# Per-batch normalisation in five attention stages of a four-layer decoder: where the affine step runs and when

**Trace summary.** How to read it: one execution, slowest core, us unless ns; L and a number is a source line. 1 busy time by engine, 2 the same in 40 slices (tenths; PEclk the granted TensorE clock), 3 DMA queues, 4 the chain that set the end, 5 groups by cost and what they waited for, 6 DMA issues and landing times. The chain is left out here.

```text
span 3406.7 us, 85314 instructions
## 1 busy us (share of the span) xinstructions
PE 2667.9 (78%) x32443; PEld 1898.6 (56%) x32443; DVE 2346.4 (69%) x7025; ACT 1990.7 (58%) x3785; POOL 1672.9 (49%) x1263
## 2 busy tenths in 40 slices
PE   1899999899749579798999999766646558768846
PEld 1677777656549456565455555444434348745546
DVE  6687778756649679766777667489863534569945
ACT  1688888756628548745555655455424615557747
POOL 3788888422268425400566556523321168805544
PEclk9999999999759779999999999877767859978958
DMA  4333333260013210000000000000016012300013
GB/s 136 66 60 62 61 60 61 35 215 2 11 57 80 68 69 2 2 1 1 2 3 3 2 3 3 2 7 22 19 62 197 4 50 68 101 25 15 2 35 103
DMA packets 103296, 151.49 MB, mean 44 GB/s; under 512 B 26266, under 2 KB 76524, under 8 KB 101756
## 3 DMA queue, kind: packets, MB, share of 16 engines
q1 hardware_dynamic: 91418, 122.93, 14.5%
q0 software_dynamic: 10912, 22.70, 2.0%
q10 hardware_dynamic: 562, 0.41, 0.1%
HBM read 81.20 MB, written 49.04 MB: 38 GB/s over the span
## 5 line engine op out<-in xcount | busy, mean ns | idle before, releaser
L551 DVE TENSOR_REDUCE MX<-banks 128x8 f32<-128x1152 f32 x128 | 173.8, 1357 | 92.6 <-PE banks L320 92.5
L2626 POOL TENSOR_TENSOR SM<-SM,RZ 128x1232 f32<-128x1232 f32 x64 | 143.9, 2249 | 159.4 <-DVE RZ L2668 159.4
L1886 POOL DMA_INDIRECT sorted_rows<-SRC,IDX x160 | 156.4, 978 | 129.3 <-DVE IDX L2015 82.8
L1899 POOL DMA_INDIRECT expert_results<-Y,DST x181 | 177.1, 978 | 82.8 <-DVE DST L2082 34.2
L1668 PE MATMUL banks<-XC,WR 128*128 128x128 f32 x1448 | 198.5, 282 | 0.8 <-ACT XC L1788 0.5
L1668 PEld LDWEIGHTS banks<-XC,WR 128*128 128x128 f32 x1448 | 181.5, 197 | 3.7 <-ACT XC L1788 2.9
L514 POOL TENSOR_TENSOR FL<-FL,sb_f_sin 128x1024 f32<-128x1024 f32 x60 | 142.2, 2369 | 82.2 <-DMA FL<-RAW 82.1
L2965 POOL TENSOR_TENSOR KQ<-T,EX 128x1024 f32<-128x1024 f32 x32 | 76.1, 2379 | 208.4 <-ACT EX L2946 208.4
L555 DVE TENSOR_TENSOR SM<-banks,MX 128x512 f32<-128x512 f32 x256 | 168.4, 679 | 0.0
L461 ACT COPY PT<-banks 128x1024 f32<-128x1024 f32 x128 | 128.4, 1003 | 54.3 <-PE banks L346 54.3
L2594 ACT COPY PT<-banks 128x1024 f32<-128x1024 f32 x128 | 129.0, 1008 | 45.1 <-PE banks L2515 44.5
(11 more groups left out here) (572 smaller groups left out, 8732.8 us busy)
## 6 DMA issues: line engine op xcount, KB each, us to landing
FL<-RAW SPq DMA_DIRECT2D x508, 64.0 KB, 2.3
sorted_rows<-in_zeros_dram SPq DMA_DIRECT2D x33, 528.0 KB, 20.7
XR<-sorted_rows SPq DMA_DIRECT2D x181, 66.0 KB, 1.9
SRC<-expert_results SPq DMA_DIRECT2D x16, 512.0 KB, 7.1
T<-s4d_k_dram SPq DMA_DIRECT2D x8, 1024.0 KB, 10.3
weight_region<-in_l_ffn__wall_dram SPq DMA_DIRECT2D x1, 4112.0 KB
film_dram<-F SPq DMA_DIRECT2D x8, 512.0 KB, 2.9
FO<-film_dram SPq DMA_DIRECT2D x8, 512.0 KB, 4.1
```

The lines of the kernel that those rows point to most:

```text
L551: nc.vector.tensor_reduce(MX[:, n % 2], sc, AXX, ALU.max).then_inc(s.mx, 1)
L1886: nc.gpsimd.indirect_dma_start(out=rows, out_offset=bass.IndirectOffsetOnAxis(ap=IDX[:, k, t:t + 1], axis=0), in_=SRC[:, t, k, :], in_offs ...
L1899: nc.gpsimd.indirect_dma_start(out=results, out_offset=bass.IndirectOffsetOnAxis(ap=DST[:, j % ST:j % ST + 1], axis=0), in_=Y[:, j % ST, : ...
L2626: nc.gpsimd.tensor_tensor(SM[:, t % 4], SM[:, t % 4], bc(RZ[:, t % 2, :].unsqueeze(2), [P, H, L]), ALU.mult).then_inc(s.nm, 1)
```

**Starting point.**

| | before |
|---|---|
| median of 3 runs | 3411.95 us (3410.8 to 3421.46) |
| profiled execution, its own time | 3408.48 us |
| its span | 3406.7 us |
| PE busy | 2667.9 us (78%) |
| DVE busy | 2346.4 us (69%) |
| ACT busy | 1990.7 us (58%) |
| POOL busy | 1672.9 us (49%) |
| granted PE clock, mean | 0.875 |

**Computes.**

```
def _layernorm(x, axis=-1, eps=1e-05):
    m = jnp.mean(x, axis=axis, keepdims=True)
    v = jnp.var(x, axis=axis, keepdims=True)
    return (x - m) / jnp.sqrt(v + eps)

# post-norm stages: x = _layernorm(x + attention(x))
#   layer 0 self-attention: 32 heads of 32, rotary, causal, 16 virtual keys
#   layer 0 cross-attention: 8 heads of 64
#   layer 1 and layer 3 cross-attention: 16 heads of 8
# layer 2 self-attention (gated linear attention) normalises its input first:
#   h = (x - mean) * rsqrt(var + eps) * w + b;  x = x + gla(h)
```

**Change tried.** In both stages of layer 0 the affine step becomes one GpSimd tensor_scalar per batch, (x - mean) * inverse, so that the shift on VectorE, the negated mean and the affine step on ScalarE are no longer there. In the 16-head cross-attention (two stages) the statistics and the affine step go batch by batch instead of by four, the affine step is the same GpSimd operation, the matmul that zeroed the output bank is replaced by start flags on the first products, and the last batch's softmax normalisation runs on VectorE. In the gated linear attention the affine steps of the input's normalisation stay on ScalarE but are listed one per batch, the statistics are listed a step earlier, and ScalarE makes the negated mean.

```diff
@@ -138,6 +138,23 @@
...
     return ins
+def pool_ln_apply_one(nc, pool, E, s, t, src, dst):
+    mv, rstd = E.ln_mv[t // GB][:, t % GB, :], E.ln_rstd[t // GB][:, t % GB:t % GB + 1]
+    pool.wait_ge(s.ln_rstd, t + 1)
+    return nc.gpsimd.tensor_scalar(dst, src, mv[:, 0:1], rstd, ALU.subtract, ALU.mult)
+def act_ln_inverse_one(nc, act, E, s, t):
+    mv = E.ln_mv[t // GB][:, t % GB, :]
+    std, rstd = E.ln_std[t // GB][:, t % GB:t % GB + 1], E.ln_rstd[t // GB][:, t % GB:t % GB + 1]
+    act.wait_ge(s.ln_var, t + 1)
+    nc.scalar.activation(std, mv[:, 1:2], ACT.Ln, bias=E.eps5[:]).then_inc(s.ln_std, 1)
+    act.wait_ge(s.ln_std, t + 1)
+    nc.scalar.activation(rstd, std, ACT.Exp, scale=-0.5).then_inc(s.ln_rstd, 1)
...
@@ -484,10 +501,7 @@
...
                     if n >= 2 * NR + 3 and n % NR == 3 and (n - 2 * NR - 3) // NR < NB:
-                        act_ln_rstd_one(nc, act, E, s, (n - 2 * NR - 3) // NR)
-                    if n >= 2 * NR + 5 and n % NR == 1:
-                        t = (n - 2 * NR - 5) // NR
-                        act_ln_apply_one(nc, act, E, s, t, E.x[:, t, :], E.x[:, t, :])
+                        act_ln_inverse_one(nc, act, E, s, (n - 2 * NR - 3) // NR)
...
@@ -516,6 +530,11 @@
...
                         nc.gpsimd.tensor_tensor(outs[a], outs[a], FL[:, q % 2, a].rearrange("p j (b q) -> p (j b) q", b=PB), ALU.add).then_inc(s.rot, 1)
+                    if q >= 11 and q % 2 == 1:
+                        t = (q - 11) // 2
+                        pool_ln_apply_one(nc, pool, E, s, t, E.x[:, t, :], E.x[:, t, :])
+                for t in range((NP * NR - 11 + 1) // 2, NB):
+                    pool_ln_apply_one(nc, pool, E, s, t, E.x[:, t, :], E.x[:, t, :])
...
@@ -598,8 +617,6 @@
...
                         dve_ln_stats_one(nc, dve, E, s, t, E.x[:, t, :])
-                    if n >= 2 * NR + 4 and n % NR == 0 and (n - 2 * NR - 4) // NR < NB:
-                        dve_ln_shift_one(nc, dve, E, s, (n - 2 * NR - 4) // NR)
...
@@ -800,9 +817,7 @@
...
                     if 5 <= i < NB + 5:
-                        act_ln_rstd_one(nc, act, E, s, i - 5)
-                    if i >= 7:
-                        act_ln_apply_one(nc, act, E, s, i - 7, XB[:, i - 7, :], E.x[:, i - 7, :])
+                        act_ln_inverse_one(nc, act, E, s, i - 5)
...
@@ -814,11 +829,14 @@
...
                 bias(0)
-                for t in range(NB):
-                    pool.wait_ge(s.rz, t + 1)
-                    nc.gpsimd.tensor_tensor(heads(t), heads(t), bc(RZ[:, t % 2, :].unsqueeze(2), [P, H, L]), ALU.mult).then_inc(s.nm, 1)
+                for t in range(NB + 5):
+                    if t < NB:
+                        pool.wait_ge(s.rz, t + 1)
+                        nc.gpsimd.tensor_tensor(heads(t), heads(t), bc(RZ[:, t % 2, :].unsqueeze(2), [P, H, L]), ALU.mult).then_inc(s.nm, 1)
                     if t % GB == 1 and t // GB + 1 < NG:
                         bias(t // GB + 1)
+                    if t >= 5:
+                        pool_ln_apply_one(nc, pool, E, s, t - 5, XB[:, t - 5, :], E.x[:, t - 5, :])
...
@@ -871,8 +889,6 @@
...
                         dve_ln_stats_one(nc, dve, E, s, i - 4, XB[:, i - 4, :])
-                    if 6 <= i < NB + 6:
-                        dve_ln_shift_one(nc, dve, E, s, i - 6)
                     for unit in due(i, 2):
...
@@ -2446,12 +2462,11 @@
...
     TAIL = 4 * L
-    with sublayer(nc, "xt_ps xt k_ps k kd v_ps v one q_ps q s_ps mx sub ex sm rz nm pt_ps pt z_ps zt o_ps rb res w_ld" + LN) as (s, ctx):
+    with sublayer(nc, "xt_ps xt k_ps k kd v_ps v one q_ps q s_ps mx sub ex sm rz nm nm_last pt_ps pt z_ps zt o_ps rb res w_ld" + LN) as (s, ctx):
         sb = E.scratch(ctx)
...
         MX = sb("MX", [P, 2, H]); SM = sb("SM", [P, 4, H, L]); PT = sb("PT", [P, 2, 4, 4, P])
-        ZERO = ctx.enter_context(nc.sbuf_tensor(f"zero_{nc.next_id()}", [1, P], BF16))
         SU = sb("SU", [P, 2, H]); RZ = sb("RZ", [P, 2, H]); ZT = sb("ZT", [P, 2, P])
...
@@ -2504,7 +2519,10 @@
...
                     if a == 0:
-                        pe.wait_ge(s.nm, t + 1)
+                        if t < NB - 1:
+                            pe.wait_ge(s.nm, t + 1)
+                        else:
+                            pe.wait_ge(s.nm_last, 1)
                     if 2 * t + a >= 1:
...
@@ -2523,10 +2541,9 @@
...
                             pe.wait_ge(s.zt, t)
-                        nc.tensor.matmul(z_bank, ZERO[:], ZERO[:], start=True, stop=False)
                     for q in (2 * a, 2 * a + 1):
                         for c in range(4):
-                            ins = nc.tensor.matmul(z_bank[32 * c:32 * (c + 1)], value_window(g, b, 4 * c + q), PT[:, t % 2, q, c, :], start=False, stop=q == 3)
+                            ins = nc.tensor.matmul(z_bank[32 * c:32 * (c + 1)], value_window(g, b, 4 * c + q), PT[:, t % 2, q, c, :], start=q == 0, stop=q == 3)
                     if a == 1:
...
@@ -2593,7 +2610,7 @@
...
-                for i in range(NB + 6):
+                for i in range(NB + 8):
                     t = i - 3
...
@@ -2610,16 +2627,12 @@
...
                         nc.scalar.activation(SM[:, i % 4], SM[:, i % 4], ACT.Exp, scale=float(D) ** -0.5).then_inc(s.ex, 1)
-                    if i >= 8 and (i - 8) % GB == 0:
-                        act_rstd(nc, act, E, s, (i - 8) // GB)
-                    if i >= 9 and (i - 9) % GB == 0:
-                        g = (i - 9) // GB
-                        act_ln_apply(nc, act, E, s, g, grp(XB, g), grp(E.x, g))
+                    if 6 <= i < NB + 6:
+                        act_ln_inverse_one(nc, act, E, s, i - 6)
...
             def _(pool):
-                nc.gpsimd.memset(VZ[:], 0.0)
-                nc.gpsimd.memset(ZERO[:], 0.0).then_inc(s.one, 1)
+                nc.gpsimd.memset(VZ[:], 0.0).then_inc(s.one, 1)
...
@@ -2635,8 +2648,11 @@
...
                 group(0)
-                for t in range(NB):
-                    normalise(t)
+                for t in range(NB + 6):
+                    if t < NB - 1:
+                        normalise(t)
+                    if t >= 6:
+                        pool_ln_apply_one(nc, pool, E, s, t - 6, XB[:, t - 6, :], E.x[:, t - 6, :])
                     if t % GB == 0 and t // GB + 1 < NG:
...
@@ -2683,18 +2699,19 @@
...
                         total(i - 1)
+                    if i == NB:
+                        t = i - 1
+                        dve.wait_ge(s.rz, t + 1)
+                        nc.vector.tensor_tensor(SM[:, t % 4], SM[:, t % 4], bc(RZ[:, t % 2, :].unsqueeze(2), [P, H, L]), ALU.mult).then_inc(s.nm_last, 1)
                     if 4 <= i < NB + 4:
...
                         nc.vector.tensor_tensor(XB[:, t, :], o_bank, XB[:, t, :], ALU.add).then_inc(s.res, 1)
-                    if i >= 7 and (i - 7) % GB == 0:
-                        g = (i - 7) // GB
-                        dve.wait_ge(s.res, GB * (g + 1))
-                        dve_ln_stats(nc, dve, E, s, g, grp(XB, g))
-                    if i >= 9 and (i - 9) % GB == 0:
-                        dve_ln_shift(nc, dve, E, s, (i - 9) // GB)
+                    if 5 <= i < NB + 5:
+                        dve.wait_ge(s.res, i - 4)
+                        dve_ln_stats_one(nc, dve, E, s, i - 5, XB[:, i - 5, :])
...
@@ -2710,15 +2727,23 @@
...
     CLIP = -math.log(1e6 - 1.0)
-    ORDER = [("st", 0), ("ap", 0), ("X", 0)]
+    ORDER = [("st", 0), ("rs", 0), ("nm", 0)] + [("xn", b) for b in range(GB)] + [("X", 0), ("st", 1)]
     for c in range(-2, B_ALL):
+        if (c + 6) % GB == 0 and (c + 6) // GB < NG:
+            ORDER += [("rs", (c + 6) // GB), ("nm", (c + 6) // GB)]
         for n, t in (("G", c + 2), ("QS", c), ("K1", c + 2), ("T1", c + 1), ("e", c + 2), ("K2", c + 2), ("T2", c + 1), ("l", c + 2), ("ES", c + 1),
-                     ("ss", c + 2), ("O", c), ("r", c + 2), ("DF", c + 1), ("V", c + 2), ("n", c + 2), ("SC", c + 1), ("OUT", c), ("rt", c + 2)):
+                     ("ss", c + 2), ("O", c), ("r", c + 2), ("DF", c + 1), ("xn", c + 6), ("V", c + 2), ("n", c + 2)):
             if 0 <= t < B_ALL:
                 ORDER.append((n, t))
-        for n, lead in (("st", 3), ("ap", 2), ("X", 1)):
-            if (c + 2 + lead) % GB == 0 and 0 < (c + 2 + lead) // GB < NG:
-                ORDER.append((n, (c + 2 + lead) // GB))
+        if (c + 7) % GB == 0 and 1 < (c + 7) // GB < NG:
+            ORDER.append(("st", (c + 7) // GB))
+        if 0 <= c + 1 < B_ALL:
+            ORDER.append(("SC", c + 1))
+        if (c + 3) % GB == 0 and 0 < (c + 3) // GB < NG:
+            ORDER.append(("X", (c + 3) // GB))
+        for n, t in (("OUT", c), ("rt", c + 2)):
+            if 0 <= t < B_ALL:
+                ORDER.append((n, t))
     UNITS = [u for u in ORDER if u[0].isupper()]
...
@@ -2796,7 +2821,7 @@
...
                     if n == "X":
-                        pe.wait_ge(s.xn, t + 1)
+                        pe.wait_ge(s.xn, GB * (t + 1))
```

(25 more changed lines are left out.)

**Forecast.** The prediction took the touched loops as near saturation on one engine: TensorE, with VectorE also near its limit in the 16-head stages. Gains of 5 + 15 + 4 = 24 us of 3,412 gave 3,388 us, range 3,368 to 3,404.

**Outcome.** The kernel now needs 1.8% less time.

| | before | after |
|---|---|---|
| median | 3412.1 us (3410.8 to 3421.46) | 3354.39 us (3350.51 to 3355.98) |
| ratio, 95% interval | | 0.9823 (0.9804 to 0.9843) |
| span of the profiled execution | 3406.7 us | 3354.2 us |
| layer 0 self-attention | 610.1 us | 610.7 us |
| layer 0 cross-attention | 212.0 us | 211.7 us |

The change takes 57.7 us off the median and 52.5 us off the profiled span. The lower four rows are lengths from the first to the last instruction of a stage's own lines, in the two traces. 36.5 of the 52.5 us come from the gated linear attention, 14.8 us from the two 16-head stages (and 2 us more from their last normalisation, whose lines are those of helpers), and none from layer 0.

The account below looks back on a forecast made before the run.

Parts of the forecast that it names:

- the linear attention's term: Gated linear attention: spreading the affine steps over batches closes 0.5 us at each of 7 group boundaries, 4 us.
- The mechanism that was named: Gated linear attention: spreading the affine steps over batches closes 0.5 us at each group boundary.
- The 16-head term: Two 16-head cross-attentions: VectorE and TensorE near their limit; shift, gaps and tail give 7.5 us per stage, 15 us.
- the shift and the gaps: 16-head stages, each: removed VectorE shift 2.5 us; gaps closed without the affine burst and zeroing matmul 2 us.
- the tail: 16-head stage end: shorter last chain 2.5 us, normalisation on VectorE 0.8 us less; split statistics' waits cost 0.5 us.
- The layer 0 term: Both stages of the first layer: 5 us, about 1 us at each tail and 3 us of small gaps.
- The danger that the prediction named: First layer: GpSimd operation delays rotation 0.5 us in 32 batches, stalling VectorE as much; 3,425 us; chance of slower 0.09.

**Why the prediction was wrong.**

The prediction said faster and was right in that, but put the gain at 24 us where it was 57.7 us, outside its range of 3,368 to 3,404 us. It was a sum of three terms, one for layer 0, one for the 16-head cross-attentions and one for the gated linear attention.

**The main cause: GpSimd's line held ScalarE up in the linear attention.** Alone, the linear attention's part of the change took 38 us off the kernel, and its stage fell from 572.3 to 535.8 us. Once in four batches, at each of the seven boundaries between groups, ScalarE waited 7.3 to 7.7 us (53.4 us over 8 waits, the one at the start being 0.3 us) for one product of 0.20 us on GpSimd that stood behind four operations of about 2 us each. ScalarE runs its program in order, so the copies behind that wait came late, and TensorE stopped for them. With only this product moved to ScalarE, and the burst of four affine steps left as it was, the kernel took 21 us less. In the change itself the product stays on GpSimd and comes nearly as late (6.3 us after its input, 7.4 us before); the affine steps that need it are listed later, and ScalarE's wait for it over the stage is 0.3 us. The Trainium skill, page "PSUM — Partial Sum Buffer", section "Engine vs sequencer instructions", says that the queues of ScalarE, VectorE and GpSimd are strictly first in, first out. The trace agrees: the product began at 1803.68 us though its input was there at 1796.2 us, and ScalarE did nothing for 7.67 us.

**The second cause: the transposition stood behind the output projection.** The next group's projections need ScalarE's copy of the transposed input, and TensorE waited 0.96 us for it at each boundary. With only the transposition moved ahead of the output projection, TensorE's wait for the copy was gone and the kernel took 10 us less. The two repairs together took 30.6 us off the stage; the last 5.9 of its 36.5 us were not traced to one edit.

**The step that failed is the linear attention's term.** The prediction read the stage as bounded by TensorE, busy 139.5 of 150 us, and priced the change at 0.5 us at each of 7 boundaries, 4 us. That size was assumed, with no row behind it. The same row held a hint: 10.5 idle us in 150, over a stage of 572 us, are 40 us to be had, and an idle share that comes back every four batches is a boundary and not a limit. The iterations in the trace of before were 19.7, 17.5, 16.1 and 16.1 us long; a boundary cost 5.0 us, and 6.1 us where the clock fell with it, ten times the 0.5 us of the prediction and more. In the two traces TensorE's idle time in the stage fell by 27 us (from 41.7 to 14.7 us) and its busy time by 9.4 us, so idle time is not all of the gain. The mechanism that was named, a burst of affine steps that spreading would dissolve, was not the main one at work: with the burst kept, the two repairs brought 30.6 of the 36.5 us. Whether the spreading brought part of the 5.9 us left stays open.

**The 16-head term was right in size, in part by luck.** It said 15 us for two stages; its parts, as listed, add up to 7.3 us a stage and not to the 7.5 us that it counted. In the traces the stages are 8.5 and 6.3 us shorter by their own lines and about 1 us each behind them; alone this part took 18 us off the median and 14.0 us off the profiled span. The profile gives two ways in which it came: in the middle of the stage VectorE is busy 68.55 of 70 us where it was 64.39, and the granted clock of TensorE in that stretch is 1.00 where it was 0.93. Four batches of the steady part take 20.6 us where they took 21.3 us, some 4 us over a stage, near the 4.5 us that the shift and the gaps were given. Some 3 us more per stage come from a group of four batches that took 24.5 us while the clock was low; the prediction had no term for the clock. Against that, the tail was given 2.8 us (2.5 and 0.8 less 0.5), and from the last residual addition to the end of the last normalisation the stage is only 1.1 us shorter (4.05 to 2.94 us). No run changed the shift, the zeroing matmul, the statistics or the last batch alone.

**The layer 0 term was too large.** It said 5 us from small gaps and shorter tails. Alone this part made no difference (0.9999, 0.9986 to 1.0012). VectorE has 16 us less to do in 490 us, and all of it became waiting: its idle time before the maximum of the scores grew from 85.3 to 101.5 us over 150 to 905 us, while TensorE, the limit, was busy 478.27 of 490 us in both traces. That row after, with the GpSimd step beside it:

```profile
L570 DVE TENSOR_REDUCE MX<-banks 128x8 f32<-128x1152 f32 x117 | 158.9, 1358 | 101.5 <-PE banks L337 101.5
...
L147 POOL TENSOR_SCALAR x_res<-x_res,ln_mv,ln_rstd 128x128 f32<-128x128 f32 x64 | 50.9, 797 | 36.0 <-ACT ln_rstd L157 35.9
```

The GpSimd step was estimated at 0.3 to 0.5 us from an addition of 128x512 in 1,274 ns; it took 797 ns. That missed size cost nothing, because GpSimd had idle time (busy 403.5 of 490 us before, 423.6 after) and no engine's wait in the trace goes back to this step. The danger that the prediction named, a delay of the rotation that the next scores need, did not come: the period of that stage stayed at 17.9 and 17.8 us per batch.

**What to carry to other kernels.**

Turn a stage's idle share on its limiting engine into microseconds over the whole stage before calling it saturated, and look at the length of its iterations: an excess that recurs with the group size is an order of work that can be mended. A tiny operation on an in-order engine costs the backlog in front of it, and so does everything behind its user; let the engine that needs the result make it, or put other work between the request and the use. Where the clock can fall in a stage, compare its iterations at the same clock before giving the difference to an edit. Work taken off an engine that already waits for the limit turns into waiting, as in layer 0.

**What the runs showed of the hardware that was not expected.**

A GpSimd tensor_scalar of 128x128 took 797 ns, where GpSimd added two tiles of 128x512 in 1,265 ns in the same stages: for a quarter of the data it took 0.63 of the time. GpSimd's product of two tiles of 128x4 took 197 ns, so a fixed cost of that size would be a quarter of the 797 ns. VectorE's tensor_scalar of 128x128 (the affine step of another stage) took 313 to 347 ns. The Trainium skill, page "GPSIMD Engine Reference", section "Engine selection", calls GpSimd's elementwise operations with one input roughly line-rate. The 797 ns for a tile of this size, more than twice VectorE's time, don't bear that out, and the measurement decides.

Where TensorE stopped at the boundaries, its clock fell at some of them. In the linear attention the granted clock was 0.98 over three stretches of 100 us before, and 1.00 from 1650 us on once TensorE no longer stopped:

```profile
1710.00:1810.00 100.00, 93.57 (x1777) 52.80 (x1779) 69.02 (x96) 57.45 (x79) 59.89 (x31) 0.98 0.01 3
...
1910.00:2010.00 100.00, 96.11 (x1876) 54.58 (x1874) 71.73 (x100) 59.13 (x79) 60.64 (x31) 0.98 0.01 3
2010.00:2110.00 100.00, 92.91 (x1754) 51.66 (x1756) 67.86 (x89) 60.82 (x83) 55.77 (x30) 0.98 0.01 3
```

In each of the three the granted clock was 0.50, the lower of its two levels (1.2 GHz), for 3.4 us, in an iteration of 19.7 us, and the iteration behind it was 1.1 us longer than its like (18.6 and 17.5 us), some 3 us in all. Repairing the waits gave back more than the waits: they sum to 26.1 us in the view of TensorE's waits, and the stage became 36.5 us shorter. The clock explains some 3 us of the difference; the rest was not traced. Why the clock fell at three of the seven boundaries and not at the others no run tells.
